# The exponential of k moves from SBUF into k's PSUM bank, and four ELUs change place

**Profiler page.** How to read it: one execution, slowest core, us unless ns; L and a number is a source line. 1 busy time by engine, 2 the same in 40 slices (tenths; PEclk the granted TensorE clock), 3 DMA queues, 4 the chain that set the end, 5 groups by cost and what they waited for, 6 DMA issues and landing times.

```text
span 147.3 us, 2115 instructions
## 1 busy us (share of the span) xinstructions
PE 130.7 (89%) x726; PEld 109.9 (75%) x726; DVE 93.7 (64%) x250; ACT 62.8 (43%) x122; POOL 56.1 (38%) x36
## 2 busy tenths in 40 slices
PE   7875994995999569679998999999999999999990
PEld 7334883784987369568987888999898888889990
DVE  0599999999949999999699599113304211120331
ACT  4063783592595537089170650335230533313300
POOL 0036890619999913330060330243330640333000
PEclk9999999599999999999999999999999999999999
DMA  4999500041400000000000000000001100000004
GB/s 132 312 369 370 225 0 2 0 147 41 172 2 0 0 0 0 4 0 0 7 0 0 0 0 0 4 0 0 0 0 57 61 29 0 0 0 0 4 0 142
DMA packets 5338, 7.67 MB, mean 52 GB/s; under 512 B 337, under 2 KB 4177, under 8 KB 5329
## 3 DMA queue, kind: packets, MB, share of 16 engines
q1 hardware_dynamic: 5328, 7.54, 15.2%
HBM read 6.49 MB, written 1.05 MB: 51 GB/s over the span
## 4 chain that ended last, share of the span: by engine, by line
PE 64%; DVE 25%; ACT 3%; DMA 3%; issue 2%; SPq 1%; DVEq 0%
PE bank L1132 30%; PE bank L1154 15%; DVE kvs L664 5%; PE bank L1053 5%; PE bank L1087 4%; DVE ln L605 4%; PE bank L1011 3%; DMA res<-x 3%; PE bank L1041 3%; DVE stats L560 2%; DVE qp L649 1%; PE bank L1075 1%; DVE res L621 1%; PE bank L992 1%; DVE nt L587 1%
## 5 line engine op out<-in xcount | busy, mean ns | idle before, releaser
L299 POOL TENSOR_TENSOR hid_lo<-eq,hid_hi 128x512 fp32r<-128x512 f32 x14 | 18.1, 1294 | 41.5 <-ACT hid_hi L329 40.0
L734 DVE TENSOR_TENSOR eq<-bank,qp 128x512 f32<-128x512 f32 x16 | 11.0, 688 | 32.3 <-PE bank L1132 25.1
L1132 PE MATMUL bank<-lnT_hi,w_lo 128*128 128x512 f32 x64 | 20.3, 397 | 0.0
L1132 PE MATMUL bank<-lnT_hi,w_hi 128*128 128x512 f32 x64 | 20.2, 397 | 0.0
L1132 PE MATMUL bank<-lnT_lo,w_hi 128*128 128x512 f32 x64 | 20.1, 394 | 0.0
L329 ACT ACTIVATE hid_hi<-eq 128x512 fp32r<-128x512 f32 x16 | 10.1, 630 | 22.6 <-PE bank L1154 18.6
L1154 PE MATMUL bank<-w_lo,hid_hi 128*128 128x256 f32 x64 | 18.1, 283 | 0.0
L1154 PE MATMUL bank<-w_hi,hid_lo 128*128 128x256 f32 x64 | 18.1, 283 | 0.0
L1154 PE MATMUL bank<-w_hi,hid_hi 128*128 128x256 f32 x64 | 18.1, 282 | 0.0
L434 ACT ACTIVATE qp<-bank 128x512 f32<-128x512 f32 x16 | 9.5, 592 | 15.4 <-PE bank L1132 15.4
L1132 PEld LDWEIGHTS bank<-lnT_lo,w_hi 128*128 128x128 f32 x64 | 12.1, 189 | 2.9
(11 more groups left out here) (112 smaller groups left out, 264.9 us busy)
## 6 DMA issues: line engine op xcount, KB each, us to landing
w_raw<-w1T SPq DMA_DIRECT2D x2, 512.0 KB, 10.1
w2a<-w2T SPq DMA_DIRECT2D x1, 1024.0 KB, 10.8
w_raw<-w3T SPq DMA_DIRECT2D x2, 512.0 KB, 3.3
out<-res SPq DMA_DIRECT2D x3, 256.0 KB, 2.1
ctx_sb<-ctxT SPq DMA_DIRECT2D x2, 256.0 KB, 3.9
res<-x SPq DMA_DIRECT2D x2, 256.0 KB, 3.6
kvs<-kv_wT SPq DMA_DIRECT2D x1, 512.0 KB, 6.2
res<-x SPq DMA_DIRECT2D x1, 512.0 KB, 7.0
```

Of the source, the lines that this page charges most:

```text
L299: nc.gpsimd.tensor_tensor(hs[1][:, i % 3, :], hid[:, i % 2, :], hs[0][:, i % 3, :], ALU.subtract).then_inc(hid_lo, 1)
L734: nc.vector.tensor_tensor(hid[:, i % 2, :], bank[where["lin", i]][:, :], gated[:, i % 2, :], ALU.mult).then_inc(hid_done, 1)
L1132: last = nc.tensor.matmul(ps[:, :], w13[wp][:, which, k, j * P:(j + 1) * P], lnT[xp][:, g, k, :], start=(n == 0 and k == 0), stop=(n == 2 ...
```

**Old kernel.**

| what | value |
| --- | --- |
| median of three executions | 149.26 us (149.08 to 149.64) |
| span of the profiled execution | 147.3 us |
| TensorE matmul busy | 130.7 us (89% of the span) |
| VectorE busy | 93.7 us (64%) |
| ScalarE busy | 62.8 us (43%) |
| GpSimd busy | 56.1 us (38%) |
| L664, k's ELU, 8 instructions | 10.4 us, mean 1310 ns |
| L664 in the chain that ended last | 5.0% of the span |

**Reference program.**

```python
# x = x + attn(layernorm(x))
q = heads(h @ q_w.T + q_b); k = heads(h @ k_w.T + k_b); v = heads(h @ v_w.T + v_b)
qp = elu(q) + 1.0
kp = elu(k) + 1.0                       # the change is here
kv = einsum('bhsd,bhse->bhde', kp, v)
z = einsum('bhsd,bhd->bhs', qp, kp.sum(axis=2))[..., None]
attn = einsum('bhsd,bhde->bhse', qp, kv) / (z + EPS)
attn_out = merge_heads(attn) @ o_w.T + o_b
# x = x + softmax(query(ctx) @ key(ctx).T) applied to layernorm(x)
# x = x + (fwht(silu(h @ W1.T) * (h @ W3.T))) @ W2.T,  h = layernorm(x)
```

**Patch.** The exponential is written over columns 0 to 255 of the PSUM bank that held k and v, instead of to SBUF, and the ELU reads it there. The bank counts as empty when the ELU is done (`k_done`) and no longer when the bias is added (`kv_done`). ScalarE's wait for an earlier ELU, which guarded the SBUF space, goes. In VectorE's program the ELUs of tiles 4 and 5 move ahead, among the attention rows of the first half, and those of tiles 6 and 7 around the first residual addition.

```diff
-        ek = ctx_sb[:, :].rearrange("p (t c) -> p t c", c=D)
...
-                    "energy": exp_done, "q": q_done, "kv": kv_done, "kvm": kvx_done, "attn": attn_done,
+                    "energy": exp_done, "q": q_done, "kv": k_done, "kvm": kvx_done, "attn": attn_done,
...
             def k_exponential(t):
 
                 act.wait_ge(kv_done, t + 1)
-                if t >= TG:
-                    act.wait_ge(k_done, t - TG + 1)
-                nc.scalar.activation(ek[:, t % TG, :].rearrange("p (k c) -> p k c", k=K), kvs[:, t, 0:K, 0:P], ACT.Exp,
-                                     bias=neg1[:, 0:1]).then_inc(k_exp, 1)
+                nc.scalar.activation(bank[where["kv", t]][:, 0:D].rearrange("p (k c) -> p k c", k=K), kvs[:, t, 0:K, 0:P],
+                                     ACT.Exp, bias=neg1[:, 0:1]).then_inc(k_exp, 1)
...
                 dve.wait_ge(k_exp, t + 1)
                 k1 = kvs[:, t, 0:K, 0:P]
-                nc.vector.scalar_tensor_tensor(out=k1, in0=ek[:, t % TG, :].rearrange("p (k c) -> p k c", k=K), scalar=1.0,
-                                               in1=k1, op0=ALU.min, op1=ALU.max).then_inc(k_done, 1)
+                nc.vector.scalar_tensor_tensor(out=k1, scalar=1.0, in1=k1,
+                                               in0=bank[where["kv", t]][:, 0:D].rearrange("p (k c) -> p k c", k=K), op0=ALU.min, op1=ALU.max).then_inc(k_done, 1)
...
             attn_denominator(0)
             attn_recip(0)
             attn_denominator(1)
+            k_elu(4)
             attn_rows(0)
+            k_elu(5)
             attn_denominator(2)
...
             kv_bias(6)
             kv_bias(7)
             split_wo()
+            k_elu(6)
             add_output(0)
-            k_elu(4)
+            k_elu(7)
             row_stats(1, 0)
             row_stats(1, 1)
             add_output(1)
             row_stats(1, 2)
             row_stats(1, 3)
             row_scale(1, 0, 0)
-            k_elu(5)
             for i in range(1, 7):
                 row_scale(1, 0, i)
-            k_elu(6)
             row_scale(1, 0, 7)
             row_scale(1, 0, 8)
-            k_elu(7)
             row_scale(1, 0, 9)
```

**Outcome.** The kernel now needs 1.2% less time.

Over 18 timed executions of each kernel the change took 147.40 us (146.45 to 149.12) and the kernel before 149.29 us. The ratio is 0.9884, with a 95% interval of 0.9865 to 0.9903: 1.2% faster, about 1.7 us. Every ratio here leaves out executions that lie over 1.5% above the fastest of the same kernel (one of the 18 of the change). The forecast was 147.8 us, with a range of 146.0 to 148.8.

The account below looks back on a forecast made before the run. VectorE's stream between TensorE's projections was taken to bound about 33 to 56 us, with TensorE almost gapless from 65. Gains of 0.6 and 0.7 us make 1.3, perhaps 1.5: 149.26 - 1.4 = 147.8 us, range 146.0 to 148.8.

Parts of the forecast that it names:

- Most of it will not arrive: Of 5.6 us coming off k's ELUs on VectorE, most is lost to later operations that wait for GpSimd.
- The 1.3 us from taking the third step and two ELUs out of the chain: Second layernorm on VectorE: third rsqrt step at about 52.3 instead of 52.9 (0.6 us), two ELUs outside the chain 0.7.
- GpSimd's burst held fixed, ending near 52.3 us: GpSimd's last instruction still ends near 52.3 us, and the rsqrt chain's operation after the first waits until then.
- the first gain: First of the ELU savings of 2.0, 1.6 and 2.0 us; the output-weight split, reached 1 us earlier, only waits longer.
- The danger that was named: Fifth exponential late on ScalarE: VectorE stands 1 to 2 us before the attention rows, end about 150.3; slower: 0.06.

**Why the prediction was right, and which two terms it lacked.**

- **The main cause.** VectorE's ELU of k with two SBUF operands waited for whatever GpSimd instruction was running; with one operand in PSUM it does not. All eight ELUs took 0.41 to 0.43 us after the change, where four had taken 1.9 to 2.5 us. That let VectorE reach the rsqrt steps of the second layernorm 7.7 us earlier (44.81 instead of 52.48 us), but most of it was lost there, and the kernel gained 1.7 us. With the new order but the operand left in SBUF the kernel took 152.7 us, 2.4% slower than before, with ELUs of 2.02 us in the median. So the order gains nothing without the operand's new place; what it adds to it was not run apart. The Trainium skill (SBUF — State Buffer, section "Who interferes with whom") says that a VectorE instruction with two SBUF inputs contends with a GpSimd instruction that reads SBUF, and that one with at most one SBUF input, outside the two-port modes, does not. The trace agrees with both halves: 2019 ns in the median with two, 427 ns at most with one, beside the same GpSimd adds.

- **"Most of it will not arrive": right.** It was forecast that the dependent rsqrt steps would take over the wait: the first passes between two GpSimd instructions, a later one waits until GpSimd's burst (its gapless run of weight adds and subtractions) ends. They did: the first three took 0.88, 2.29 and 2.27 us, the third ending 0.03 us after the burst. With GpSimd's last three instructions cut to 4 elements of a row they took 0.17, 0.17 and 0.16, and the kernel 142.5 us, 5.2 us less than the change. Not all of that is the steps: by the profiles of that run and of the change TensorE's third output projection came 5.95 us earlier, 4.43 of it up to VectorE's blocks of batch 3, which is the steps' wait but for 0.4, and 1.52 behind them, where TensorE's clock did not fall.

- **The 1.3 us from taking the third step and two ELUs out of the chain: right, with the parts sized a little off.** From the end of the burst to the shift it took 3.54 us before and 2.38 after, 1.16 us less: 0.74 from the steps (0.6 was forecast), 0.42 from the two ELUs (0.7 was forecast; they had lain partly in the pauses between the dependent steps). With only the first four tiles in PSUM it took 3.54 us still.

- **GpSimd's burst held fixed, ending near 52.3 us: wrong.** The forecast gave the ELU of tile 1 (1.94 us before) no part in the path, and let VectorE's split of the output weights eat the first gain. But the split started 3.3 us earlier (40.10 instead of 43.39) and took 0.96 instead of 1.80 us. And the ELU's wait had held up the biases of tile 3, then ScalarE's exponential, then the cast that the burst's first instruction waits for. At the same full clock that instruction started 4.21 us after GpSimd's one before it with the ELU in PSUM, and 5.25 us with it in SBUF: 1.04 us. The first four tiles alone in PSUM made the kernel 0.8 us faster (ratio 0.9944, 0.9917 to 0.9971), and in its profile the burst, the shift and the blocks of batch 3 all came 0.99 us earlier. With the whole change the burst ended 1.98 us earlier in the two profiles; 1.04 is the ELU, 0.3 goes with a half clock at 26 to 29 us that only the profile of before had, 0.3 is an earlier start, 0.3 a slightly shorter burst. The 1.04 holds at full clock only: in an execution of the change with extra products that had the half clock at 26 to 29 us, the instruction started 5.74 us after the one before it, no sooner than the 5.57 of the kernel before.

- **Missing: TensorE's clock.** TensorE's products of the second half (k times v, the cross attention) no longer waited for ELUs and were done by 51.7 us, while VectorE reached the next hand-over at 53.5 and the one after at 56.9. TensorE stood idle for 1.92 and 2.24 us with 1.17 us of work between, and the granted clock fell to 0.50, 1.2 instead of 2.4 GHz, from about 56 to 63 us. From VectorE's blocks of batch 3 to TensorE's third output projection it took 8.98 us instead of 7.47. With six extra products in each gap the clock stayed at 1.00 there, the stretch took 7.48 us, and the kernel 146.35 us (ratio to before 0.9804, against 0.9884 for the change). In 16 of 18 executions of the change the mean clock was 0.961 to 0.976, in 19 of the kernel before 0.983 to 1.000, so the fall goes with the change and not with one execution.

- **The sum.** That the forecast gain of 1.4 us and the measured 1.7 lie so close is partly luck: the two missing terms nearly cancel, about 1.0 us from the earlier burst and 1.2 us back through the clock (1.98 and 1.51 in the two profiles). The danger that was named, an exponential of tile 5 that comes late ahead of the attention rows, did not arise in the profile of the change: that ELU started at 34.86, right behind the rows before it. In the profile with 12 and 16 extra products it started 0.65 us late for that reason.

- **Not settled.** The executions of the change scatter from 146.45 to 149.12 us. An estimate from the mean clocks: the profile of the change, with the fall at 56 to 63 us alone, has 0.974. Five executions had 0.961 to 0.963, as a further 3.5 us at half clock would make it, and took 148.19 us in the median, against 147.27 for the eleven at 0.970 to 0.976. The profile with six extra products in each gap, of an execution of 148.15 us with the half clock at 26 to 29 us and a late burst, fits that, but none of the five was profiled, and why the clock falls there in some executions is open. The split of the output weights, too, varies, 1.80 us before, 0.96 in the profile of the change and 2.82 with the first four tiles alone, as it meets GpSimd's instructions early or late; its share in the scatter was not tried.

**What to carry to other kernels.**

Beside a busy GpSimd, look at which VectorE operations have two SBUF inputs, and give the ones on the path an operand that is in PSUM anyway; but then follow the next such operations behind them, because the wait moves to them, and a chain of small dependent ones can lose a whole GpSimd instruction per step. Ask also what a faster operation releases: here the ELU of tile 1 set, at full clock, when GpSimd's burst began. And when one engine's work comes earlier and the other's does not, read the granted clock after the new gap: a few products that fill it were worth about 1.2 us here, and too many (12 and 16) worth nothing.

**What the runs showed of the hardware.**

- A VectorE instruction on 128x4 elements took 2.29 us beside GpSimd's back-to-back adds, 0.17 us without them: nearly as long as a 128x1024 instruction of GpSimd (2.36 us). Each of three dependent steps ended only at a boundary between two GpSimd instructions, or at the end of the last. The Trainium skill (SBUF — State Buffer, section "Who interferes with whom") says of VectorE's two-port modes, in which it contends with GpSimd, that "Whoever issues first gets the shared pair for the whole instruction". The rows fit that: the steps begun at 45.72 and 48.05 us end 0.02 and 0.03 us after GpSimd's instructions. The second of them has two SBUF inputs; whether the first, with one, ran in a two-port mode no run shows.
- Two idle gaps of TensorE of 1.92 and 2.24 us had 1.17 us of work between them; in the second the granted clock fell to 0.50. With gaps of 0.77 and 0.93 us, the rest filled, it stayed at 1.00 in that stretch.
- An extra 128x128 by 128x128 product in f32 took 0.22 us at full clock (2.68 us for 12 in the chain of waits), twice what had been reckoned from the transposes of that size, eight of which took 0.87 us.
